# K, V and the variances of K computed in the states of the scan instead of ahead of the scores

## The edit

- Nine of the scan's states (2 to 10) take one *task* each: K for tile 0 to 3, the variances of K, V for block 0 to 3. The task's result goes to bank 5, which C's row also uses. In these states PE issues no fillers; it does the task where C's pair stood, then the sum over e, then waits until ACT has moved the result out (`kv_sb`), and spreads C after that. The other states keep the fillers.
- ACT moves each result out two scan states later by its own count (`keep_task`) and squares K's tiles.
- A variance is now computed in four blocks of 128 columns, each to a partition group of its own: 128 rows x 128 columns in place of 32 x 512. `headrow` exists once per group. Roots and reciprocals are taken on 128 x 128. A row is spread in one pass of 32-bit products in place of two parts. K's root and reciprocal are taken before the ternary sums.
- On PE, after the ternary product: K's rows, turns of xn, Q with its variances in between, vrep, eight fillers, Q's rows. Products that were placed between the row spreadings are gone. The scale of the heads' norm moves from DVE to ACT (`key_scaled`, `query_scaled`).
- Tiles get other slots of the arena; the load of the next context waits for `vrep_ready`.

The diff, cut to what the text speaks of:

```diff
-    headrow = sb("headrow", [32, 8, P], F32R)
+    headrow = sb("headrow", [P, 8, P])
...
             for b in range(1, B):
-                sp.wait_ge(ctx_free.sem, ctx_free.at(b, 0))
+                sp.wait_ge(vrep_ready.sem, vrep_ready.at(b, 0))
...
+            for c in range(1, LT):
+                pool.wait_ge(setup_iota, 3 + c)
+                pool.tensor_copy(headrow[32 * c:32 * (c + 1), :, :], headrow_f).then_inc(setup_iota, 1)
...
+            def keep_task(b, i):
+                if not 0 <= i < TASKS:
+                    return
+                act.wait_ge(kv_ready.sem, kv_ready.at(b, i + 1))
+                if i < KT:
+                    act.activation(K[i][:, 0:MAIN], ps[:, 5, 0:MAIN], ACT.Identity, bias=qkbias[:, KT + i:KT + i + 1])
+                    act.activation(K[i][:, MAIN:L], ps[:, 5, MAIN:L], ACT.Identity,
+                                   bias=qkbias[:, 2 * KT + i:2 * KT + i + 1]).then_inc(kv_sb.sem, 1)
+                    act.wait_ge(kv_sb.sem, kv_sb.at(b, i + 1))
+                    act.activation(sqk[:, i], K[i], ACT.Square).then_inc(sqk_ready.sem, 1)
+                elif i == KT:
+                    act.activation(sdk, ps[:, 5, 0:P], ACT.Copy).then_inc(kv_sb.sem, 1)
+                else:
...
+                    act.activation(Vn[0:n, j], ps[0:n, 5, :], ACT.Copy).then_inc(kv_sb.sem, 1)
...
                     i.then_inc(dA_ready.sem, 1)
+                    keep_task(b, n - 2 - FIRST_TASK)
...
                 load_table(ACT.Sqrt)
+                act.wait_ge(kv_sb.sem, kv_sb.at(b, KT + 1))
+                act.activation(sdk, sdk, ACT.Sqrt, bias=eps[:, 1:2]).then_inc(std_ready.sem, 1)
...
+                for i in range(KT):
+                    key_scaled(i)
+                for i in range(KT):
+                    act.wait_ge(proj_ready.sem, proj_ready.at(b, i + 1))
+                    act.activation(Q[:, i], ps[:, 4 + i, :], ACT.Identity, bias=qkbias[:, i:i + 1]).then_inc(qc_ready.sem, 1)
...
+                    elif i == KT:
+                        pe.wait_ge(sqk_ready.sem, sqk_ready.at(b, KT))
+                        for c in range(LT):
+                            for k in range(KT):
+                                m = pe.matmul(ps[32 * c:32 * (c + 1), 5, 0:P], headvar[:, KT + k, :], sqk[:, k, c * P:(c + 1) * P],
+                                              start=(k == 0), stop=(k == KT - 1))
...
-                    if n + 2 < DS:
+                    if 0 <= t < TASKS:
+                        pe.wait_ge(c_sb.sem, c_sb.at(b, n + 2))
+                        task(t)
+                    elif n + 2 < DS:
                         spread_c(n + 2)
...
+                    if 0 <= t < TASKS:
+                        pe.wait_ge(kv_sb.sem, kv_sb.at(b, t + 1))
+                        spread_c(n + 2)
...
+                def rows_out(first, bank, row):
+                    for i in range(KT):
+                        for c in range(LT):
+                            rows = slice(32 * c, 32 * (c + 1))
+                            m = pe.matmul(ps[:, bank + c, i * P:(i + 1) * P], headrow[rows, first + i, :], row[rows, :],
+                                          start=True, stop=True)
+                    m.then_inc(rb_ready.sem, 1)
...
+                def query_variance(i):
+                    pe.wait_ge(sq_ready.sem, sq_ready.at(b, i + 1))
+                    for c in range(LT):
+                        m = pe.matmul(ps[32 * c:32 * (c + 1), 0, 0:P], headvar[:, i, :], sq[:, i, c * P:(c + 1) * P],
+                                      start=(i == 0), stop=(i == KT - 1))
...
+                    if e == 0:
+                        pe.wait_ge(rb_used.sem, rb_used.at(b, KT))
                     else:
+                        query_variance(e - 1)
+                query_variance(KT - 1).then_inc(var_ready.sem, 1)
...
+                dense(DENSE, 2)
+                pe.wait_ge(rrow_ready.sem, rrow_ready.at(b, 2))
+                rows_out(0, 4, sdr)
...
+                dve.wait_ge(std_ready.sem, std_ready.at(b, 1))
+                dve.reciprocal(rk, sdk).then_inc(rrow_ready.sem, 1)
                 for t in range(LT):
                     dve.wait_ge(ffn_ready.sem, ffn_ready.at(b, t + 1))
...
+                for i in range(KT):
+                    times_row(i, K[i], 0)
                 for t in range(LT):
                     dve.wait_ge(xT_ready.sem, xT_ready.at(b, t + 1))
...
+                dve.wait_ge(std_ready.sem, std_ready.at(b, 2))
+                dve.reciprocal(sdr[:, :], sdr[:, :]).then_inc(rrow_ready.sem, 1)
+                for i in range(KT):
+                    times_row(KT + i, Q[:, i], 4)
+                    if i == 1:
+                        dve.wait_ge(vrep_ready.sem, vrep_ready.at(b, 1))
```

More of the change, by code:

```diff
@@ L172, in program @@
     assert nc.sbuf_base == arena_offset + arena_bytes
-    siluz, U, delta, du = (arena[:, i] for i in range(4))
+    U, delta, du = (arena[:, i] for i in range(1, 4))
+    siluz = delta
     conv = du
@@ L652, in _, with key_scaled @@
                                    scale=rstd[:, t:t + 1]).then_inc(xn_ready.sem, 1)
[L653 to L662, removed]
+                def key_scaled(i):
+                    act.wait_ge(rb_used.sem, rb_used.at(b, i + 1))
+                    act.activation(K[i][:, 0:MAIN], K[i][:, 0:MAIN], ACT.Identity, bias=aff[:, 3:4], scale=aff[:, 2:3])
+                    act.activation(K[i][:, MAIN:L], K[i][:, MAIN:L], ACT.Identity, bias=aff[:, 5:6],
+                                   scale=aff[:, 4:5]).then_inc(qk_final.sem, 1)
@@ L663, in _ @@
                 act.wait_ge(var_ready.sem, var_ready.at(b, 1))
-                act.activation(sdr[:, :], ps[0:32, 4, :], ACT.Sqrt, bias=eps[0:32, 1:2]).then_inc(std_ready.sem, 1)
+                act.activation(sdr[:, :], ps[:, 0, 0:P], ACT.Sqrt, bias=eps[:, 1:2]).then_inc(std_ready.sem, 1)
                 load_table(ACT.Exp)
[L666 to L679, removed]
-                                       bias=aff[:, 5:6]).then_inc(qk_final.sem, 1)
@@ L832, in spread_c, with task @@
                         pe.wait_ge(c_sb.sem, c_sb.at(b, n))
-                        for _ in range(FILLERS):
-                            pe.matmul(ps[:, 5, :], identb[:, :], W3[:, 0, 0, :], start=True, stop=True)
+                        if not FIRST_TASK <= n - 2 < FIRST_TASK + TASKS:
+                            for _ in range(FILLERS):
+                                pe.matmul(ps[:, 5, :], identb[:, :], W3[:, 0, 0, :], start=True, stop=True)
                     spread(n, C_AT, c_ready, 5)
+                def task(i):
+                    if i < KT:
+                        for k in range(KC):
+                            pe.matmul(ps[:, 5, 0:MAIN], Wk[:, k, i * P:(i + 1) * P], ctx[:, k, 0:MAIN], start=(k == 0),
+                                      stop=(k == KC - 1))
+                        for k in range(KC):
+                            m = pe.matmul(ps[:, 5, MAIN:L], Wkd[:, k, i * P:(i + 1) * P], ctx[:, k, MAIN:L],
+                                          start=(k == 0), stop=(k == KC - 1))
+                    elif i == KT:
[4 more added lines that the diff above has]
+                                              start=(k == 0), stop=(k == KT - 1))
+                    else:
+                        j = i - KT - 1
+                        n = P if j < LT - 1 else MAIN - 3 * P
+                        for k in range(KC):
+                            m = pe.matmul(ps[0:n, 5, :], ctx[:, k, j * P:j * P + n], Wv[:, k, :], start=(k == 0), stop=(k == KC - 1))
+                    m.then_inc(kv_ready.sem, 1)
                 pe.wait_ge(xdr_ready.sem, xdr_ready.at(b, 1))
@@ L920, in _ @@
-                pe.wait_ge(qc_ready.sem, qc_ready.at(b, 4))
-                def dense(n, bank):
-                    for _ in range(n):
-                        pe.matmul(ps[:, bank, :], identb[:, :], W3[:, 0, 0, :], start=True, stop=True)
-                for j in range(2):
-                    for k in range(KC):
-                        value_half(j, 1 + j, k)
-                dense(8, 3)
-                pe.wait_ge(rrow_ready.sem, rrow_ready.at(b, 1))
-                pe.wait_ge(std_ready.sem, std_ready.at(b, 1))
@@ L947, in scores @@
+                pe.wait_ge(crep_ready.sem, crep_ready.at(b, 1))
+                for k in range(KC):
+                    i = pe.matmul(ps[:, 3, :], ctxrep[:, k].rearrange("p g d -> p (g d)"), Wvd[:, k, :],
+                                  start=(k == 0), stop=(k == KC - 1))
+                i.then_inc(vrep_ready.sem, 1)
+                dense(DENSE, 2)
+                pe.wait_ge(rrow_ready.sem, rrow_ready.at(b, 2))
+                rows_out(0, 4, sdr)
                 def scores(it):
@@ L949, in scores @@
                     tile = pair // 2
[L950 removed]
+                    if t == 0:
+                        pe.wait_ge(qk_final.sem, qk_final.at(b, KT + tile + 1))
                     if it >= 2:
```

169 lines of the change are left out of this document (67 added, 102 removed).

## What the kernel has to compute

```python
x = x + tanh(g) * ssm(ctx, layernorm(x))     # selective scan, 512 channels, 16 states
x = x + tanh(g) * ternary_ffn(layernorm(x))
x = x + tanh(g) * attn(layernorm(x), ctx)    # 16 heads of 32
x = x + tanh(g) * moe(layernorm(x))          # 32 experts, top 6

# scan, per state n:  state = state * exp(d * A[n]) + d * u * B[n];  y += state * C[n]
# attention:  q = ln_head(layernorm(x) @ Wq + bq)
#             k, v from ctx: 496 main rows, 16 more rows with own weights (dca)
#             k = ln_head(ctx @ Wk + bk);  v = ctx @ Wv + bv
#             out = softmax(q k^T) v  over the main rows  +  the same over the 16 rows
```

## Baseline

| | |
|---|---|
| median of 3 runs | 2466.11 us (2459.76 to 2471.64) |
| profiled execution, its time | 2465.26 us |
| its span | 2463.5 us |
| PE busy | 1992.3 us, 81% |
| DVE busy | 1631.5 us, 66% |
| ACT busy | 1187.2 us, 48% |
| POOL busy | 1128.9 us, 46% |
| mean granted clock of TensorE | 0.877 |

### Its profile

One profiled execution on the slowest core, in us unless ns is written; L12 is line 12 of the kernel. 1 busy time (PEld: TensorE's weight loads), 2 busy tenths in 40 slices (PEclk: granted clock), 3 DMA queues, 4 the chain that ended last, 5 costly groups with the idle time before them and its releaser, 6 DMA issues.

```text
span 2463.5 us, 34698 instructions
## 1 busy us (share of the span) xinstructions
PE 1992.3 (81%) x9632; PEld 1193.0 (48%) x9632; DVE 1631.5 (66%) x1982; ACT 1187.2 (48%) x2061; POOL 1128.9 (46%) x585
## 2 busy tenths in 40 slices
PE   3888998787996969996879998935688888888884
PEld 1333454233453324553324556312477777777773
DVE  8994546994567984447994555500587877778773
ACT  3442445451464443444442552000477888778783
POOL 4550242550351630341640450671377777776673
PEclk7898769798897989578899898957899999999997
DMA  5000000000000000000000005000476777677646
GB/s 194 0 0 1 9 1 1 0 0 1 9 2 1 1 0 9 3 1 1 0 0 1 1 1 188 27 9 17 126 153 147 158 159 163 142 150 154 144 54 102
DMA packets 52521, 131.34 MB, mean 53 GB/s; under 512 B 11258, under 2 KB 11706, under 8 KB 51270
## 3 DMA queue, kind: packets, MB, share of 16 engines
q0 software_dynamic: 32048, 62.79, 14.9%
q1 hardware_dynamic: 20374, 67.28, 8.1%
HBM read 203.33 MB, written 51.08 MB: 103 GB/s over the span
## 4 chain that ended last, share of the span: by engine, by line
PE 19%; issue 8%; DVE 8%; another core or an unknown queue 5%; SPq 3%; ACT 3%; DVEq 3%; DMA 2%; ACTq 2%; POOL 0%; POOLq 0%
PE ps L1124 6%; ACT wgup L739 2%; PE ps L1081 2%; DVEq L1621 2%; PE ps L985 2%; DVE arena L1326 1%; DVE arena L1329 1%; PE ps L956 1%; DMA region<-in_w_gu 1%; DVE aTp L1636 1%; ACTq L738 1%; PE ps L1092 1%; PE ps L1065 1%; PE ps L1013 1%
## 5 line engine op out<-in xcount | busy, mean ns | idle before, releaser
L518 POOL TENSOR_TENSOR arena<-arena,prob_scale 128x992 f32<-128x992 f32 x128 | 235.2, 1841 | 606.6 <-DVE prob_scale L1452 606.6
L512 POOL TENSOR_TENSOR arena<-arena,Cr 128x2048 f32<-128x2048 f32 (+1 forms) x60 | 263.2, 4387 | 299.3 <-DVE arena L1329 299.3
L550 POOL DMA_INDIRECT out<-region,meta x127 | 291.4, 2294 | 151.6 <-ACT region L771 106.4
L1124 PE MATMUL ps<-wgup,GTp 128*128 128x384 f32 x1524 | 308.9, 352 | 2.0 <-DVE GTp L1612 2.0
L1124 PE MATMUL ps<-wdnp,aTp 96*128 96x512 f32 x762 | 212.0, 414 | 105.2 <-DVE aTp L1636 104.7
L1622 DVE TENSOR_TENSOR wgup<-region,wgup 128x1536 fp32r<-128x1536 f32 x127 | 223.2, 1758 | 109.7 <-issue 82.5
L1124 PEld LDWEIGHTS ps<-wgup,GTp 128*128 128x128 f32 x1524 | 270.2, 195 | 4.6 <-DVE GTp L1612 3.1
L855 PE MATMUL ps<-arena,ident 128*128 128x512 f32 x512 | 247.5, 628 | 15.6 <-POOL arena L512 9.8
L542 POOL DMA_INDIRECT region<-Hd,meta x127 | 205.8, 1621 | 108.6 <-DMA meta<-listd 70.2
L1439 DVE TENSOR_REDUCE nm<-ps 128x2 f32<-128x992 f32 x128 | 151.8, 1189 | 140.0 <-PE ps L956 140.0
L739 ACT ACTIVATE wgup<-region 128x1536 fp32r x127 | 189.4, 1492 | 63.2 <-issue 33.2
(11 more groups left out here) (274 smaller groups left out, 3493.7 us busy)
## 6 DMA issues: line engine op xcount, KB each, us to landing
region<-in_w_gu SPq DMA_DIRECT2D x127, 768.0 KB
region<-in_w_dn SPq DMA_DIRECT2D x127, 384.0 KB
out<-region SPq DMA_DIRECT2D x1, 4352.0 KB, 15.4
Hd<-arena SPq DMA_DIRECT2D x16, 256.0 KB, 6.7
out<-X SPq DMA_DIRECT2D x16, 256.0 KB
out<-out POOLq DMA_DIRECT2D x1, 4096.0 KB, 22.9
X<-in_x SPq DMA_DIRECT2D x1, 3072.0 KB
ctx<-in_ctxT SPq DMA_DIRECT2D x4, 512.0 KB, 3.8
```

Source lines behind the costliest of these rows:

```text
L512: pool.tensor_tensor(hs[n % 3][:, :e], hs[n % 3][:, :e], Cr[:, n % 2, :].unsqueeze(1).to_broadcast([P, e, L]), ALU.mult).then_inc(hc_ready ...
L518: pool.tensor_tensor(Pr[:, s, :, 0:MAIN], Pr[:, s, :, 0:MAIN], escale[:, s, :].unsqueeze(2).to_broadcast([P, 2, MAIN]), ALU.mult)\
L550: pool.indirect_dma_start((out, out2)[s % 2], bass.IndirectOffsetOnAxis(meta[:, s, 0:1].bitcast(U32), 0), Yb[:, s % 4], None, compute_op=A ...
L1124: ins = pe.matmul(out, a(pa), w(pw), start=(first and i == 0), stop=(last and i == 2))
```

## Expected

No single bound: DVE in the scan, PE from ternary products to scores, PE and its clock in attention. Profiled 2465.3 us, less 78 for the shrunk stretch, plus 4 for the scan, gives 2391 us; 8-in-10 range 2335 to 2440.

## Measured

Run time went down by 4.2%.

The changed kernel takes 2359.26 us (median, 2351.96 to 2382.07) where the kernel before takes 2469.83 (2441.74 to 2480.33): a ratio of 0.958, 95% interval 0.954 to 0.962. Ratios here are formed from the fast executions of either kernel, so they differ a little from the quotient of the medians. The profiled execution is 2366.8 us, its span 2365.0, 98.5 shorter than before. That nearness is no merit of the sum: two steps of it missed, in opposite directions.

A forecast was written before the change was run, and what follows sets the result against it.

The forecast's parts named there:

- Scan: Sixteen scan states, nine with tasks: PE's lag grows to 3.4 to 5.8 us, 4.1 free; stall 0 to 1.7 a batch, 1 taken.
- The variance task: K's variance in a scan state, 32 instructions: 3.5 us one behind another, 1.08 with the four partition groups side by side.
- Rival 3: Clock stays low in the scan's task states; low through nine states loses 55 us a batch, total 2610; chance 0.05.
- steps (a) to (f): Behind the ternary products: K's rows 1.5 us, query products from 8.0, variance at 24.8, Q's rows to 29.9, scaling to 33.8.
- The clock in the stretch: Between ternary products and attention's first turn: longest empty place on PE 1.4 us, so the clock stays high.
- rival 2: Clock falls in the thinner stretch: at the query products 2400 us, or at the small scores 2422; chance 0.18.
- Attention: Two of the four batches' attentions have long low-clock stretches, as before the change; a long stay costs 27 us.
- rival 1: Attention's long low-clock stays change in number: one or none, 2364 or 2337 us, chance 0.28; three or four, 2418 or 2445, 0.13.
- POOL's three copies at setup: At setup, three further copies on POOL go ahead of its wait for the loads; counted as free.

The follow-up runs named there:

- best: hold_more without the changed kernel's own eight fillers behind the context's product: 2303.66 us.
- gap_only: Changed kernel with unread products ahead of K's rows, around the small scores and ahead of attention's first turn, none between the turns of x: 2336.24 us.
- hold_more: Changed kernel with unread products around the small scores, ahead of K's rows, between turns of x, and ahead of attention's first turns and the small turn: 2310.37 us.
- k_again_held: hold_more without the products ahead of K's rows, attention's second and third turn and the small turn, K's products repeated unread in their old place: 2361.79 us.

## Afterwards

### Why the prediction was right or wrong

*Scan (4 us forecast, 0.6 measured).* Right, near its low end. In the second batch the sum over e starts up to 467.85 - 464.50 = 3.35 us behind POOL, where 3.4 to 5.8 were reckoned and 4.1 were free. In the four batches it is up to 4.4, 3.4, 3.6 and 4.9 (1128.39 - 1123.46). In the task states DVE waits for a pair longer than its usual 0.10 us only in the two batches above 4.1, the first (0.20) and the fourth (0.21 and 0.54), as the mechanism said. The variance task was the term between two bounds, 1.08 and 3.5; it takes 2.46. Rival 3, the low clock in the task states, did not come: the window that answers to the first of the earlier trace rows has 0.90 where it was 0.91.

```profile
65.00:172.00 107.00, 97.39 (x272) 43.06 (x273) 104.10 (x48) 54.41 (x94) 63.95 (x15) 0.90 0.00 0
```

*The stretch, steps (a) to (f).* Right in mechanism and size. Row spreading takes 1.17 (1.5 forecast), query products start 8.05 us in (8.0), a variance step takes 0.42 (0.45); at a held clock the last of them ends 24.9 us in (24.8) and the stretch is 44.4 (43.9). Root and reciprocal are hidden as said; best shows that they are so without the fillers too.

*The clock in the stretch.* This is the step that failed: "The longest empty place here is 1.4 us, so I leave the clock high". The 1.4 us are what the sum leaves between the turns and the query products (6.6 to 8.0); there the run has 0.78. The empty place ahead of the turns was overlooked: from the end of K's rows (1.5) to ACT's first tile (3.0 and a quarter of 2.93) it is 2.2 us by the same figures, and in the run it was 2.78, since PE had done K's rows at 212.5 and the first turn could start only at 215.30, when ACT's first tile was written. In front of the small scores the idle places were 1.66 and 1.04; there only rival 2 reckoned with a fall.

So rival 2 came true: at the small scores in all four batches (10.61, 10.27, 8.88 and 10.61 us against 5.56), at the query products in the first and the fourth (16.85 and 17.02 us against 15.11). The stretches gave 54.7 us where a held clock gives 75.6 (18.9 x 4): a loss of 20.9 where the forecast put none, some 18 of it at the small scores. Rival 2's own price, 31, took both as slow in all four batches.

The rule that I had set against the change is that of the Trainium skill, page TensorE: Matmul & The Clock Gate, section Part 4: PE-mode transpose: a transpose doesn't count as busy time of PE in the same way as other products, and the high clock doesn't set in for it. These runs don't bear that out as the cause. gap_only keeps the turns bare and its clock at 1.00, hold_more's attention is at 1.00 with its turns in it, and the small scores, where most was lost, start 28 us behind the last turn of xn. That turns hold the clock less well than other products is not excluded: k_again_held lost it behind 2.61 us of turns and 2.45 of idle time. The same page's section Part 1, HAM oscillation — how this bites in real kernels, tells of waits between groups of products that let the clock fall, so that the next group starts cold, at the low clock. That is nearer to what the trace shows, though the waits there are for transfers and those here, of 2.78, 1.66 and 1.04 us, for ACT.

*Attention.* "With two long low stretches in attention as now" failed: none was long, which is rival 1's best end (-54 us). The forecast of two had no ground in the code: executions of the kernel before lie between 2416 and 2490 us, and between 2383 and 2398 once the idle place at the entry is filled. Why the changed kernel, with that place open, is mostly short stays open; its ten executions lie within 2352 to 2382, the 35 of before from 2416 to 2490. So 53.4 of the 98.5 us between the two profiled executions were luck, as far as the prediction goes.

*POOL's three copies at setup* were free as said: they took 4.2 us from 7.41 on, and POOL then waited 21.8 us for the loads. The 2.7 us by which the first scan is later have another cause, which wasn't tried.

Together: 2391 + 20.9 (clock) + 2.4 (78 less 75.6) - 53.4 (attention) - 3.4 (scan) + 8.1 (experts) + 2.7 (first scan) = 2368.3; the profiled execution is 2366.8.

### What to carry to other kernels

Taking work off PE's path thins what holds its clock: look for each idle place that the change opens or leaves (here they were 0.8 to 3.5 us), and price the products behind it at the low level. Filling the places behind which the clock fell with unread products was worth 49 us here beyond the change (2359 to 2310), and one place 74 us in the kernel before; one place filled out of several was worth nothing in the changed kernel. Before two versions are compared, hold the clock in both, or a spread like the 74 us between executions of one kernel (before, 2416 to 2490) will be read as the change.

### What the runs showed of the hardware that was not expected

- Once low, the clock of attention stayed at 0.50 for a time that differed between identical batches (attentions of 100.9 to 129.3 us), though PE was busy all the time (126.03 of 127.69 us in the earlier trace rows); with no fall at the entry the same work ran at 1.00 from end to end in 94.13 us. What ends a low stay is open.
- The fall came late: in the changed kernel the window behind the 2.78 us begins at 1.00 and is low from 216 us on, when the turns run. So the idle time and the products that paid for it stand apart in the trace.
- Four partition groups: K's variances go through one group after another, eight instructions each, and take 2.46 us for 32; a step of Q's has two instructions in each group and takes 0.42, four steps 1.7. That the order makes the difference was not tried.
